# Drains of GpSimd behind the scatters of rows and behind each scatter-add of a routed tile

## The diff under test

A drain of GpSimd is put behind the wait for the landed scatters of rows, and one behind each of the 39 scatter-adds, between its issue and the next turn's waits.

```diff
                 pool.wait_ge(s["scattered"], 16 * 2 * NT)
+                pool.drain()
                 pool.wait_ge(s["x_out"], 16 * NGT)
                 for t in range(ET):
                     pool.wait_ge(s["ysb_done"], t + 1)
                     after(pool, "y_out", 16 * t)
                     pool.indirect_dma_start(out[:, :], bass.IndirectOffsetOnAxis(ap=xrow(t)[:, 2 * H:2 * H + 2].bitcast(I32), axis=0),
                                             xrow(t)[:, 0:2 * H].bitcast(F32), None, compute_op=ALU.add).then_inc(s["y_out"], 16)
+                    pool.drain()
                 pool.wait_ge(s["y_out"], 16 * ET)
```

## What the kernel has to compute

```python
def moe_forward(hidden_states, router_w, w1, w2, w_gate, w_up, w_down):
    x = hidden_states.reshape(-1, h)                    # 2048 x 256
    logits = x @ router_w
    top_logits, top_indices = jax.lax.top_k(logits, 2)
    scores = jax.nn.softmax(top_logits, axis=-1)
    ...
    permuted = x[sorted_pos // 2]                       # rows grouped by expert
    for e in range(8):
        f1 = permuted * mask @ w1[e]
        g, u = jnp.split(f1, 2, axis=-1)
        out = out + jnp.where(mask, silu(g) * u @ w2[e], 0.0)
    ...
    combined = (unperm.reshape(T, 2, h) * scores[..., None]).sum(axis=1)
    shared = jax.nn.silu(x @ w_gate) * (x @ w_up) @ w_down
    return (combined + shared).reshape(b, s, h)
x = x + _L0_xattn_ref(_layernorm(x), ctx_2048, ...)
x = x + moe_forward(_layernorm(x), ...)
```

## Where the time went without the edit

| | before |
|---|---|
| time, median of 3 runs | 1008.35 us (1007.67 to 1011.25) |
| profiled execution, its own time | 1016.82 us |
| its span | 1015.1 us |
| TensorE busy | 948.4 us (93%) |
| VectorE busy | 797.5 us (79%) |
| ScalarE busy | 736.3 us (73%) |
| GpSimd busy | 451.4 us (44%) |
| DMA `out<-xn` on the chain that ended last | 13% |

### Its profile

How to read it: one execution, slowest core, us unless ns; L and a number is a source line. 1 busy time by engine, 2 the same in 40 slices (tenths; PEclk the granted TensorE clock), 3 DMA queues, 4 the chain that set the end, 5 groups by cost and what they waited for, 6 DMA issues and landing times.

```text
span 1015.1 us, 21692 instructions
## 1 busy us (share of the span) xinstructions
PE 948.4 (93%) x7240; PEld 675.8 (67%) x7240; DVE 797.5 (79%) x1706; ACT 736.3 (73%) x1364; POOL 451.4 (44%) x673
## 2 busy tenths in 40 slices
PE   5478999999999999999999999999998899999992
PEld 2366777777777777777777777766555566666661
DVE  7678999999999999999999999976995654444441
ACT  6868888888888888888888898853655455555551
POOL 5224565465465455555555555511066113333332
PEclk9789999999999999999999999999999899999997
DMA  9923301001001001001001001214367513433321
GB/s 267 248 71 77 63 28 43 27 27 43 27 28 43 27 27 43 27 28 43 27 28 42 27 27 44 89 52 163 109 204 228 193 33 48 74 49 52 44 32 21
DMA packets 37162, 70.35 MB, mean 69 GB/s; under 512 B 4032, under 2 KB 25152, under 8 KB 36928
## 3 DMA queue, kind: packets, MB, share of 16 engines
q1 hardware_dynamic: 27600, 54.39, 16.8%
q0 software_dynamic: 9456, 14.59, 8.5%
HBM read 55.52 MB, written 18.68 MB: 73 GB/s over the span
## 4 chain that ended last, share of the span: by engine, by line
PE 65%; DMA 15%; issue 6%; DVE 6%; ACT 4%; POOL 1%; POOLq 0%; SPq 0%; ACTq 0%; DVEq 0%
PE b_pj L329 22%; DMA out<-xn 13%; PE b_sc L355 10%; PE b_tr L345 8%; PE b_o L382 7%; PE b_acc L419 5%; PE b_pt L372 3%; PE b_pj L1321 2%; PE b_o L1366 2%; PE b_tr L1321 1%; DMA prob<-in_w_all 1%; PE b_sc L1321 1%; PE b_pj L1254 1%; DMA wload<-in_ffw 1%; DVE a L1640 1%
## 5 line engine op out<-in xcount | busy, mean ns | idle before, releaser
L664 POOL TENSOR_TENSOR root<-vareps,neghalf 128x4 f32<-128x4 f32 (+1 forms) x128 | 174.5, 1363 | 10.0
L657 POOL TENSOR_TENSOR var<-ssq,unit 128x4 f32<-128x4 f32 (+1 forms) x128 | 53.3, 416 | 252.2 <-DVE ssq L496 252.2
L329 PE MATMUL b_pj<-w_hi,xq 128*128 128x512 f16 x384 | 147.4, 384 | 1.8 <-DVE xq L647 1.5
L329 PE MATMUL b_pj<-w_lo,xq 128*128 128x512 f16 x384 | 146.6, 382 | 0.0
L430 ACT ACTIVATE sq<-b_pj 128x512 f32<-128x512 f32 x192 | 114.3, 596 | 43.5 <-PE b_pj L329 40.9
L496 DVE TENSOR_REDUCE ssq<-sq 128x4 f32<-128x512 f32 x192 | 130.1, 678 | 11.8 <-ACT sq L430 11.8
L507 DVE TENSOR_TENSOR nrm<-raw,rstd 128x512 f32<-128x512 f32 x192 | 128.2, 668 | 1.1 <-POOL rstd L668 0.8
L1230 POOL DMA_INDIRECT out<-xn x39 | 60.6, 1554 | 153.4 <-DMA out<-xn 104.7
L355 PEld LDWEIGHTS b_sc<-kT,qT 128*128 128x128 f32 x1024 | 122.0, 192 | 5.0 <-ACT qT L456 0.3
L355 PE MATMUL b_sc<-kT,qT 128*128 128x64 f32 x1024 | 122.3, 273 | 0.0
L345 PE MATMUL b_tr<-ident,nrm 128*128 128x128 f32 x768 | 116.6, 275 | 5.1 <-DVE nrm L507 4.9
(11 more groups left out here) (314 smaller groups left out, 2258.5 us busy)
## 6 DMA issues: line engine op xcount, KB each, us to landing
nst<-in_ffw SPq DMA_DIRECT2D x40, 512.0 KB, 3.7
wload<-in_ffw SPq DMA_DIRECT2D x20, 512.0 KB
xbuf<-zero SPq DMA_DIRECT2D x39, 129.0 KB, 2.8
xn<-xbuf SPq DMA_DIRECT2D x9, 516.0 KB, 4.1
x_sb<-in_x SPq DMA_DIRECT2D x4, 512.0 KB, 13.6
wproj<-in_ctxT SPq DMA_DIRECT2D x1, 2048.0 KB, 10.4
xhl<-in_w_all SPq DMA_DIRECT2D x4, 512.0 KB, 20.8
wproj<-in_wprojT POOLq DMA_DIRECT2D x4, 512.0 KB, 5.8
```

The lines of the kernel that those rows point to most:

```text
L329: last = pe.matmul(o, x, w[kind][:, k, at:at + BANK], start=(k == 0 and n_ == 0), stop=(k == KT - 1 and n_ == len(terms) - 1))
L664: pool.tensor_tensor(root[:, r % 2, c, :], vareps[:, r % 2, c, :], neghalf[:, 0:1].unsqueeze(2).to_broadcast(shape), ALU.pow).then_inc(s[" ...
```

## Timing with the edit

Change in run time: -0.26%.

| | before | after |
|---|---|---|
| time, median of 20 runs each | 1007.76 us (1006.84 to 1011.32) | 1005.9 us (1003.89 to 1007.29) |
| ratio | | 0.9974, 95% interval 0.9966 to 0.9982 |
| profiled execution, its own time | 1016.82 us | 1004.9 us |
| span | 1015.1 us | 1003.2 us |
| last scatter-add starts / end of span | 1004.03 / 1015.1 us | 998.98 / 1003.2 us |

The kernel became about 2.6 us faster by the ratio (0.0026 x 1007.76), 1.9 us by the medians.

A forecast was written before the change was run, and what follows sets the result against it. The prediction took GpSimd's chain of scatter-adds to set the kernel's end; it summed 1008.35 + 0 us, with a few tenths for 40 more instructions, to 1008.5 us, range 1004 to 1017.

The forecast's parts named there:

- Nothing is removed: Whole kernel: both waits for the landing and the data moved stay the same, so the sum is 1008.35 + 0 us.
- The chain of scatter-adds sets the end, and what a turn grows by counts in full: Loop of 39 scatter-adds: turns of 4.59 us end the kernel some 4 us behind the compute; any growth counts fully.
- A drain in the loop ends in the 2.2 us between its scatter-add's end and the landing, and costs nothing: Loop: instruction done after 1.55 us, landing after about 3.75 us; a drain waiting only for GpSimd's own work adds 0.
- The other way that the prediction named: Loop: drain released only by the landing, 0.3 us in each of 38 turns, +11.4 us, 1019.8 us; slower by over 0.5%: 0.20.
- The 0.7 us after the landing are the wake-up of a waiting engine: Loop, landing to next issue: this 0.7 us is wake-up, which a drain ahead of the wait should leave unchanged.
- The first drain falls into idle time: Behind the landed scatters of rows: this drain falls into 36.59 us of GpSimd idle time before the first scatter-add.

## Looking back

### Why the prediction was right or wrong

The prediction was 1008.5 us and no change within 0.5%; measured were 1005.9 us against 1007.76 before, ratio 0.9974 (0.9966 to 0.9982). The size stayed within the bound that it called no change, but the difference is real and faster, and its cause was not in the sum.

**Main cause.** GpSimd's drain has to deal with each transfer that GpSimd has issued since its last drain, about 0.08 us for each. The kernel already ended on such a drain, the one that closes the program block, with 87 transfers behind it: 6.85 us at the very end, when everything else was done. With the added drains it takes 0.055 us. Of these 6.80 us, the drain behind the scatters of rows takes 3.6 us for nothing, since it does its 3.99 us in idle time: with that drain alone the closing one took 3.23 us and the ratio was 0.997 (0.9955 to 0.9985), as much as with all 40. The 39 drains of the loop remove the other 3.2 us at the end and lengthen each turn by 0.09 us, 3.4 us in all, so that they bring nothing: with them alone, where the first of them also held up the chain by 2.0 us, the ratio was 0.9992 (0.998 to 1.0004).

**The step that failed: "Nothing is removed".** By this step the change takes no time out of the kernel. It was reasoned from the kernel's text, which shows both waits for landings kept. The end of the trace was left out: the last scatter-add starts at 1004.03 us and lands after about 3.75, so at 1007.8, and the span ends at 1015.1. Those 7.3 us could be read before the change was made, and had no owner in the sum. One look at the line of the block's close names the owner: a drain of GpSimd of 6.85 us. The Trainium skill, page "Perfetto Trace Analysis", section "Sequencer-only Instruction (DRAIN, etc)", says that the profiler reports such an instruction from the moment when its semaphores are satisfied to the end of its execution. The trace agrees, as that drain starts at 1008.0 us, 0.2 us behind the last landing, and takes the same time when a drain is written by hand there (6.85 us, the closing one then 0.04 us).

**The chain of scatter-adds sets the end, and what a turn grows by counts in full.** Right up to the last landing, behind which the closing drain came. 34 of 39 starts waited for the landing before them in both kernels. With the drain behind the scatters alone the last scatter-add started at 995.62 us and with all 40 drains at 998.98, 3.4 us later, as the 38 steps of 0.09 us give. That is one pair of traces: a trace without a drain in the loop, whose transfers landed late, had its last start at 999.33.

**A drain in the loop ends in the 2.2 us between its scatter-add's end and the landing, and costs nothing.** Wrong. The drains took 4.10 us (median) from 0.2 us ahead of the scatter-add's start, so they ended 3.9 us behind that start, not at 1.55 us. Each of the 39 ended 0.072 to 0.083 us behind the landing of its own scatter-add, whether that landed after 3.6 or 4.7 us: the drain is held by the landing. The wait for the landing, which began to release GpSimd 0.023 us behind it before, did so at 0.117 us, and what follows, to the next start, stayed at 0.728 and 0.724 us. Over the turns from the sixth on, the median from landing to next start grew from 0.751 to 0.841 us. It was 0.752 us in all three other traces without drains in the loop and 0.841 us in the other one with them, so that this growth stands clear of the variation of the landings. The other way that the prediction named, a drain released only by the landing at 0.3 us for a turn (+11.4 us), had the mechanism right and the price three times too high. The 0.07 us between landing and end of the drain is close to the 0.08 us that a drain takes for a transfer landed long ago; that it is the same work is not shown.

**The 0.7 us after the landing are the wake-up of a waiting engine.** Only 0.023 us lie between the landing and the step that ends the wait. The other 0.7 us lie between that step and the start of the next scatter-add, and the drains left them as they were, as the prediction had it.

**The first drain falls into idle time.** Right: it ran from 796.2 to 800.2 us, and the first scatter-add came at 819.4. But its value was not zero: it is the part of the change that makes the gain.

**What stays open.** The sum -6.80 + 3.4 us gives -3.4, the ratio -2.6 (-3.4 to -1.8) and the medians -1.9 us. The landings in the loop vary between executions by more than this remainder (the mean turn was 4.61, 4.63, 4.63 and 4.73 us in the four traces without drains in the loop, which is 4.6 us over 38 turns), so it isn't assigned. That the traced execution of before was 9 us longer than its median comes from one stop of TensorE, VectorE and ScalarE near 785 us which no other trace shows; what stopped them was not found.

### What to carry to other kernels

Account for the stretch between the last landing and the end of the span: if GpSimd issued many transfers, its closing drain takes time for each of them, here 87 x 0.079 = 6.85 us, and the busy times of the profile don't show it. Put one drain of GpSimd where it idles anyway, behind as many of its transfers as possible; there is nothing to gain by one in each turn of a chain that waits for landings: here the 39 cost 3.4 us and saved 3.2.

### What the runs showed of the hardware

A GpSimd drain costs by the number of transfers that GpSimd issued since its last one: 1.37, 2.66, 3.23, 3.99 and 6.85 us for 16, 32, 39, 48 and 87, though all had landed (the 16 plain ones had been issued hundreds of microseconds before). With no transfer behind it, it took 0.04 to 0.06 us. The closing drains of the other engines took 0.12 us (SyncE, which issued 141 transfers), 0.46 (VectorE), 0.50 (ScalarE) and 0.67 us (TensorE), so the price is GpSimd's own. The Trainium skill, page "DMA: Bandwidth & Descriptors", section "SWDGE vs HWDGE vs iDMA", says that for transfers issued from GpSimd its cores compute the descriptors in software and write them to rings, which SyncE's do not pass; the difference between the two engines' drains fits that, but no run here shows what the drain does with the rings.

A drain directly behind a transfer in flight didn't end until that transfer had landed: with 39 such drains in the loop each ended 0.072 to 0.083 us behind its landing. With 48 older transfers behind it as well, the first one took 6.12 us in place of 4.1 and ended 2.06 us behind the landing.
